# A two-layer graph network on one core: the edge network's first layer moved to the edge stage, and the attention's queries kept as three 2-byte parts

**Trace summary.** One profiled execution on the slowest core, in us unless ns is written; L12 is line 12 of the kernel. 1 busy time (PEld: TensorE's weight loads), 2 busy tenths in 40 slices (PEclk: granted clock), 3 DMA queues, 4 the chain that ended last, 5 costly groups with the idle time before them and its releaser, 6 DMA issues. The chain is left out here.

```text
span 4564.1 us, 65938 instructions
## 1 busy us (share of the span) xinstructions
PE 4076.8 (89%) x16821; PEld 2284.3 (50%) x16821; DVE 3406.7 (75%) x9321; ACT 2709.6 (59%) x7220; POOL 2830.7 (62%) x2744
## 2 busy tenths in 40 slices
PE   7999969999999989699667988888989999999967
PEld 3456635555555545466454444444445555555543
DVE  8523349999999978577637888888888888888873
ACT  3222238888888831233446777777777777777720
POOL 3777767777777721033406777877778777777700
PEclk9999989999999999899888999999999999999988
DMA  5351138888888822467658999999999899898853
GB/s 185 117 185 54 47 131 259 254 253 253 255 258 255 249 95 63 163 200 227 224 205 253 225 228 220 223 223 224 221 228 221 212 218 223 216 215 211 182 176 131
DMA packets 368713, 910.66 MB, mean 200 GB/s; under 512 B 60879, under 2 KB 113086, under 8 KB 368089
## 3 DMA queue, kind: packets, MB, share of 16 engines
q0 software_dynamic: 209424, 663.87, 56.1%
q1 hardware_dynamic: 148287, 222.61, 14.8%
q10 hardware_dynamic: 10650, 20.19, 1.2%
HBM read 679.00 MB, written 227.92 MB: 199 GB/s over the span
## 5 line engine op out<-in xcount | busy, mean ns | idle before, releaser
L2197 POOL DMA_INDIRECT mid_acc<-m_out,m_il x416 | 693.7, 1668 | 143.8 <-issue 112.1
L2593 PE MATMUL m_pws<-m_w_s,m_hid 32*128 32x512 f32 x832 | 471.2, 647 | 146.7 <-DVE m_msg L2273 126.7
L2187 POOL DMA_INDIRECT m_drow<-mid_drow,m_ig x416 | 420.6, 1011 | 277.5 <-issue 113.3
L878 POOL DMA_INDIRECT s_kv<-mid_kv_rows,keep_slot x440 | 423.6, 963 | 189.0 <-PE s_pm L1105 125.8
L418 POOL DMA_INDIRECT mid_slots<-sort_rec,f_row x416 | 422.1, 1015 | 141.5 <-issue 96.3
L1105 PE MATMUL s_pm<-s_kv,keep_free 128*128 128x260 f32 x1760 | 466.3, 388 | 47.9 <-ACT s_kv L1022 38.9
L2601 PE MATMUL m_pm<-m_msg,m_same 128*128 128x512 f32 x832 | 487.1, 668 | 8.3 <-ACT m_out L2423 7.8
L2486 PEld LDWEIGHTS m_pip<-keep_ident,m_drow 128*128 128x128 f32 x2496 | 364.3, 202 | 242.8 <-issue 201.2
L2187 POOL DMA_INDIRECT m_srow<-mid_srow,m_ig x416 | 402.8, 968 | 126.9 <-issue 122.3
L2594 PE MATMUL m_pwf<-m_w_f,m_hid_f 32*128 32x512 f32 x832 | 476.6, 654 | 0.0
L1086 PE MATMUL s_pq<-queries_q,s_sameT 128*128 x880 | 464.7, 610 | 0.5 <-DVE s_kv L909 0.4
(11 more groups left out here) (399 smaller groups left out, 8613.5 us busy)
## 6 DMA issues: line engine op xcount, KB each, us to landing
mid_ys<-e_y SPq DMA_DIRECT2D x57, 256.0 KB, 3.5
e_line<-in_src_lines POOLq DMA_DIRECT2D x52, 256.0 KB
m_line<-in_src_lines SPq DMA_DIRECT2D x104, 128.0 KB, 6.0
m_xT<-mid_xhT SPq DMA_DIRECT2D x100, 128.0 KB, 6.1
g_a<-mid_acc SPq DMA_DIRECT2D x50, 256.0 KB, 3.5
keep_w<-in_w SPq DMA_DIRECT2D x16, 512.0 KB, 8.8
s_kv<-mid_kv_rows,keep_slot POOLq DMA_INDIRECT x440, 5.2
mid_slots<-sort_rec,f_row POOLq DMA_INDIRECT x416, 2.1
```

The lines of the kernel that those rows point to most:

```text
L878: pool.indirect_dma_start(kv[:, t % R, :], None, io["kv_rows"], bass.IndirectOffsetOnAxis(ap=keep.slot[:, t, 0:1], axis=0),).then_inc(s_g[ ...
L2187: pool.indirect_dma_start(row, None, table, bass.IndirectOffsetOnAxis(ap=ig[:, n, t:t + 1], axis=0),).then_inc(s_g[t % S], 16)
L2197: pool.indirect_dma_start(io["acc1"][k % NACC], bass.IndirectOffsetOnAxis(ap=il[:, t:t + 1], axis=0), out[:, k % R, :], None, compute_op=A ...
L2593: pe.matmul(pws[k % 2][:], hid[lanes, par, :], w_s2[lanes, :], start=True, stop=True)
```

**Old kernel.**

- Median of three runs: 4549.26 us
- The profiled execution's own time: 4566.09 us
- Its span: 4564.1 us
- TensorE busy, share of the span: 89%
- VectorE busy: 75%
- GpSimd busy: 62%
- ScalarE busy: 59%
- Granted TensorE clock, mean: 0.951
- Bytes moved: 910.66 MB, mean 200 GB/s

**Task.**

```python
att = einsum('mhd,mhd->mh', Q[receivers], K[senders]) / sqrt(64)
att = exp(att + 3.0 - att.max());  att = att / segment_sum(att, receivers)[receivers]
agg = segment_sum(att[..., None] * V[senders], receivers)
```

```python
w = ssp(edge_attr @ W_f1) @ W_f2 * (ssp(s0 @ W_s1) @ W_s2)     # ssp(x) = softplus(x) - log 2
out0 = w1 * x0e * sh0 + w4 * einsum('eum,em->eu', x1e, sh1) / sqrt(3)
out1 = w2 * x0e * sh1 + w3 * x1e * sh0
out = segment_sum(edge_feat, edge_dst)
```

**Modification.**

1. The front reads the queries one node tile at a time (`queries(n)`, 25 DMAs of 256 KB, into the free buffer `xh`). ScalarE copies a tile to 2-byte floats (`part(n, 0)`, the high part), VectorE subtracts it (`rest`), ScalarE copies the rest (`part(n, 1)`, the middle part), VectorE subtracts again and writes the low part (`low_part`). The three parts sum to the float32 query exactly.
2. In the attention `expand` makes three 2-byte products that accumulate in the same PSUM bank, in place of one float32 product. `sameT` is 2-byte too.
3. The first layer leaves the attention. In the edge stage `hidden` makes it, 128 columns at a time, beside the other hidden sums in a bank of twice the width; `soften` and `hid` there work on 256 columns. The attributes are read there, and `hid_f` is gone.
4. R is 12 and LEAD 4 in the attention; `line` has two buffers in place of four.
5. In the edge stage `away_from` writes into `same` directly, so it waits for the sums of two groups ago, which before only `equals` did, three steps later.
6. The loops of the front's mixer on ScalarE and SyncE are written out; some buffers of the front lie elsewhere.

```diff
@@ front0, SyncE @@
-                for i in range(NB):
-                    queries(i)
-                with sp.Fori(1, NT // 2) as i:
-                    for k in range(2):
-                        node_tile(2 * i + k, k)
-                node_tile(NT - 1, 0)
+                queries(0)
+                queries(1)
+                for b in range(2, NT):
+                    node_tile(b, b % 2)
+                    queries(b)
@@ front0, VectorE @@
+                def rest(n):
+                    vec.wait_ge(s_high, n + 1)
+                    vec.tensor_tensor(xh[:, n % 2, :], xh[:, n % 2, :], keep.Q[:, n, 0, :], ALU.subtract).then_inc(s_rest, 1)
+
+                def low_part(n):
+                    vec.wait_ge(s_middle, n + 1)
+                    vec.tensor_tensor(keep.Qlow[:, n, :], xh[:, n % 2, :], keep.Q[:, n, 1, :], ALU.subtract).then_inc(s_low, 1)
+
                 def mix(b):
                     mix_sums(b)
+                    rest(b)
                     mix_values(b)
+                    low_part(b)
                     mix_elu(b, isinstance(b, int) and b == NT - 1)
@@ front0, ScalarE @@
+                def part(n, k):
+                    if k == 0:
+                        act.wait_ge(s_q_in[n % 2], 16 * (n // 2 + 1))
+                    else:
+                        act.wait_ge(s_rest, n + 1)
+                    act.activation(keep.Q[:, n, k, :], xh[:, n % 2, :], ACT.Copy).then_inc((s_high, s_middle)[k], 1)
+
                 def mix(b):
+                    part(b, 0)
                     for k in range(2):
+                        if k == 1:
+                            part(b, 1)
@@ attend0 @@
-        R, NL, T, VH = 14, 4, 3, H // 2
-        MESSAGE, SUM, ADD, LEAD = 7, 8, 9, 5
+        R, NL, T, VH = 12, 2, 3, H // 2
+        MESSAGE, SUM, ADD, LEAD = 7, 8, 9, 4
@@ attend0, VectorE @@
-                    if (i := step(t, 8)) is not None:
-                        vec.wait_ge(s_soft, 3 * (i + 1))
-                        need(vec, s_out[i % 2], 16 * (i // 2))
-                        vec.scalar_tensor_tensor(hid[:, i % 2, :], pre[:], 0.0, soft, ALU.max, ALU.add).then_inc(s_hid, 1)
@@ attend0, TensorE @@
-                    pe.matmul(pq[t % 2][:], sameT[:, t // 4 % T, P * (t % 4):P * (t % 4 + 1)], keep.Q[:, node, :],
-                              start=True, stop=True).then_inc(s_mm, 1)
+                    mine = sameT[:, t // 4 % T, P * (t % 4):P * (t % 4 + 1)]
+                    for k in range(2):
+                        pe.matmul(pq[t % 2][:], mine, keep.Q[:, node, k, :], start=k == 0, stop=False)
+                    pe.matmul(pq[t % 2][:], mine, keep.Qlow[:, node, :], start=False, stop=True).then_inc(s_mm, 1)
...
-                    if (i := step(t, 2)) is not None:
-                        first_layer(i, q)
-                        layers += 1
@@ edges1 @@
-        soft, hid = s.sb("soft", [P, P]), s.sb("hid", [P, 2, P])
+        soft, hid = s.sb("soft", [P, 2 * P]), s.sb("hid", [P, 2, 2 * P])
@@ edges1, SyncE @@
-                def hidden_in(b):
+                def attributes(b):
 
-                    need(sp, s_wm, EU * (b - 1))
-                    sp.dma_start(hid_f[:, b % 2, :], io["hid_f"][b]).then_inc(s_hf[b % 2], 16)
+                    need(sp, s_h, EU // B * (b - 1))
+                    sp.dma_start(attr[:, b % 2, :], io["attr"][b]).then_inc(s_attr[b % 2], 16)
@@ edges1, ScalarE, away_from and equals @@
-                        need(act, s_same, q - 1)
-                    ins = act.activation(away[:, q % 2, a, :], line[:, q % G, a, :], ACT.Abs, bias=keep.src[:, B * q + a:B * q + a + 1],
+                        need(act, s_seg, B * (q - 1))
+                    ins = act.activation(same[:, q % 2, a, :], line[:, q % G, a, :], ACT.Abs, bias=keep.src[:, B * q + a:B * q + a + 1],
                                          scale=-1.0)
@@ edges1, TensorE, hidden and weights @@
                     q = 4 * b + k // B
+                    need(pe, s_hid, q)
+                    pe.wait_ge(s_attr[b % 2], 16 * (b // 2 + 1))
+                    for n in range(B):
+                        rows = slice(HID * n, HID * (n + 1))
+                        pe.matmul(ph[rows, P:2 * P], w_f1[rows, :], attr[rows, b % 2, P * (k // B):P * (k // B + 1)], start=True, stop=True)
                     pe.wait_ge(s_ipT, q + 1)
...
-                    pe.matmul(pwf[k % 2][:], hid_f[turned, b % 2, cols], w_f2[turned, :], start=True, stop=True).then_inc(s_wm, 1)
+                    pe.matmul(pwf[k % 2][:], hid[turned, par, P:2 * P], w_f2[turned, :], start=True, stop=True).then_inc(s_wm, 1)
```

More of the change, by code:

```diff
@@ L657, in mix @@
                     act.dma_start(io["qT"][b], y[:, 0, :]).then_inc(s_q, 16)
-                mix(0)
-                with act.Fori(1, NT - 1) as b:
+                act.wait_ge(s_k, STEPS)
+                for b in range(NT - 1):
                     mix(b)
@@ L820, in attend0 @@
             "distances", "same", "first_heads", "last_heads", "sums", "added"))
-        s_wf1, s_pf, s_pre, s_soft, s_hid = (s.sem(n) for n in ("hidden_weights", "hidden_sums", "hidden_copied", "soft_steps", "hidden"))
-        s_attr, s_out = ([s.sem(f"{n}{k}") for k in range(2)] for n in ("attributes", "hidden_out"))
-        STEP = 16
-        def step(t, late):
-            i, k = divmod(t - late, STEP)
-            return i if k == 0 and 0 <= i < EB else None
         def scores(t):
@@ L845, in _ @@
                 lines = io["loc_l"].rearrange("(q a) p -> q (a p)", a=4)
-                def attributes(i):
-                    need(sp, s_pf, i - 1)
-                    sp.dma_start(attr[:, i % 2, :], io["attr"][i]).then_inc(s_attr[i % 2], 16)
-                def hidden_out(i):
-                    sp.wait_ge(s_hid, i + 1)
-                    sp.dma_start(io["hid_f"][i], hid[:, i % 2, :]).then_inc(s_out[i % 2], 16)
                 def line_in(q):
@@ L857, in line_in @@
                     sp.dma_start(line[:, q % NL, :], lines[q:q + 1, :]).then_inc(s_line[q % NL], 16)
-                for q in range(NL):
+                for q in range(G):
                     line_in(q)
-                for j in range(4):
-                    sp.dma_start(w_f1[HID * j:HID * (j + 1), :], io["w_f1"][:, :]).then_inc(s_wf1, 16)
-                attributes(0)
-                attributes(1)
-                for q in range(NL, G):
-                    line_in(q)
-                    if (i := step(4 * (q - NL), 0)) is not None and i + 2 < EB:
-                        attributes(i + 2)
-                    if (i := step(4 * (q - NL), 16)) is not None:
-                        hidden_out(i)
-                for k in range(2):
-                    sp.wait_ge(s_out[k], 16 * (EB // 2))
             @block.gpsimd
@@ L1056, in _ @@
                             equals(q)
-                    for n in range(4):
-                        if (i := step(t, 3 + n)) is not None:
-                            soften(i, n)
             @block.tensor
@@ L1063, in _ @@
                 pe.wait_ge(s_const, 2)
-                layers = 0
-                def first_layer(i, g):
-                    if i == 0:
-                        pe.wait_ge(s_wf1, 64)
-                    pe.wait_ge(s_attr[i % 2], 16 * (i // 2 + 1))
-                    need(pe, s_pre, i)
-                    need(pe, s_low, g)
-                    for k in range(4):
-                        rows = slice(HID * k, HID * (k + 1))
-                        ins = pe.matmul(pz[rows, :], w_f1[rows, :], attr[rows, i % 2, :], start=True, stop=True)
-                    ins.then_inc(s_pf, 1)
                 def spread(q):
@@ L2937, in program @@
                     keep.sort.tiles, keep.sort.reached = (early.enter_context(nc.sbuf_tensor(f"sort_{n}", [NT, ST], F32)) for n in ("tiles", "reached"))
-                keep.Q = s1.sb("q", [P, NT, D])
+                keep.Q = s1.sb("q", [P, NT, 2, D], BF16)
+                keep.tables = Kept()
+                with ExitStack() as early:
+                    keep.tables.bias, keep.tables.xn, keep.tables.xnT, keep.tables.xhT, keep.tables.rows = (
+                        early.enter_context(nc.sbuf_tensor(f"tables_{n}", [P, k, w], F32)) for n, k, w in (
+                            ("bias", 3, D), ("xn", 2, D), ("xnT", 3, D), ("xhT", 2, D), ("rows", 3, ACCW)))
+                keep.Qlow = s1.sb("q_low", [P, NT, D], BF16)
                 run(front0)
@@ L3057 @@
     "drow": [NP, DW],
-    "hid_f": [EB, P, D],
 }
```

73 lines of the change are left out of this document (28 added, 45 removed).

**Effect.** Run time went down by 1.3%.

The changed kernel takes **4499.49 us** (median of 3 runs, 4487.24 to 4500.53) against 4549.26 before: a ratio of 0.9872, 95% interval 0.9843 to 0.9901, so 50 us less in the medians, and 45 to 71 by the interval. Forecast were 4482 us and 67 us less (0.9853), inside that interval. The profiled execution took 4487.24 us for a span of 4484.5, against 4566.09 and 4564.1 before: 79 us less, more than the medians differ by.

A forecast was written before the change was run, and what follows sets the result against it. A closed loop bounds the attention (shift, exponentials, message, sums, spread, expand, product, shift); GpSimd's issue of indirect DMAs sets the edge stage. Terms -29-1-43+2+1+3 = -67 us off 4549 give 4482 us, range 4440 to 4540.

The forecast's parts named there:

- First layer: In the attention, moving the first layer out saves 1.13 us for each of 26 parts, 29 us less.
- Passes: In the attention, three 2-byte products for one float32 product save 0.39 us per group, 43 us less.
- The part of 0.09: In the attention, 0.09 us gained per group between `spread` and `expand`, where 4-byte weights had still to be loaded.
- The upper bound, 0.58: In the attention, the most the three products could gain per group, 0.58 us, where VectorE has no wait left.
- Ring and lead: In the attention, with ring 12 and lead 4 only the latest gathers come too late: 2 us, bounds 0 and 15.
- Front: In the front, query parts are hidden by scatters and TensorE's idle time; `low_part` in the last tile adds 1 us.
- Edge stage: In the edge stage, the moved first layer and the wait of `away_from` add 3 us, bounds -5 and 101.
- (1): In the attention, the three 2-byte products give nothing: 4525 us, chance 0.10.
- (2): In the attention, the products give all that VectorE leaves, 63 us in place of 43: 4462 us, chance 0.08.
- (3): In the attention, TensorE's clock falls; with every tenth group hit it costs 58 us: 4540 us, chance 0.07.
- (4): In the attention, gathers land later than 7.2 us after issue; at 8.4 the loss is 131: 4613 us, chance 0.04.
- (5): In the edge stage, the longer chain to `hid` holds GpSimd's gathers; all 101 us on the path: 4580 us, chance 0.05.

The follow-up runs named there:

- the swap on ScalarE: The changed kernel with ScalarE's message of a group's third step put ahead of the exponentials: 4476.03 us, ratio 0.9811 to the kernel before.
- messages first and two passes: The changed kernel with ScalarE's messages ahead of its exponentials and the low part left out of the product: 4472.06 us, ratio 0.9822.

**Why the prediction was right, and where its terms were off.**

**First layer, 26 x 1.13 = 29 us.** Right in mechanism and size: 29.0 measured alone, and groups of 9.05 us are down from about two for each part to two in all.

**Passes, 109 x 0.39 = 43 us.** The mechanism was right, the size too large. The part of 0.30, from 0.22 us per pass, was measured exactly: the period fell from 8.52 to 8.22, and a pass more adds 0.21. The part of 0.09, "from `spread` to `expand`", never came: I had put the 0.32 us down to the loading of 4-byte weights, and it stands with 2-byte ones, with and without address instructions. The wide weights did cost time there, but inside the product, and the 0.30 already holds it. Behind `spread` the first of the pair's two instructions takes 0.697 us, elsewhere 0.592; that is why the pair took 1.12 there and 1.02 with most other tiles. The first pass behind `spread` takes 0.390, elsewhere 0.379. So of the 0.30 (from 0.96 to 0.66 us between the first start behind `spread` and the sums) 0.09 are the weights and 0.21 the rest, and the prediction counted 0.09 for the weights a second time, in the distance from `spread`. The step that failed is that choice, worth 109 x 0.09 = 10 us. The measured term is 34. The upper bound, 0.58, could not be had by the passes alone, but the rest of VectorE's wait was there to be taken: the swap on ScalarE took 0.23 of the 0.28 left.

**Ring and lead, 2 us.** No cost was measured. The term was small, but the reckoning under it (issued 7.2 us ahead of need, landing after 5.2) was needed, since at lead 3 the cost is 35 us.

**Front, 1 us.** 2.8 us in the profiled execution: 0.60 of `low_part`, as counted; 0.9 and 1.2 in the two sets of eight products, which ran at a lower clock than before, behind 31.09 us of idle time of TensorE against 28.47. With ring 11 the first set took 4.55 us behind 33.66 idle, so the length of the idle time does not decide it, and these 2.1 us are not shown to be the change's. The chain of waits of the prediction had no term for them. The start of the attention gave 1.8 back, 1 was forecast. One profile does not hold these few us: the last of the 416 scatters starts between 625.6 and 632.0 us in the ten kernels that make the parts and between 623.6 and 628.2 in the four that do not, and the end of the front follows it. The term may be some us larger than 2.8; no run takes the parts out alone.

**Edge stage, 3 us.** Within the 1884 to 1903 us of all runs; doubling the suspected cost moved it by 0.7. (TensorE's work before is 4.27 us per tile by its sum; the 4.24 beside it is a slip that changes nothing.) GpSimd's wait for the hidden sums, 12.6 us in 216 tiles before, is 5.7 in 218 now.

```profile
L2142 POOL DMA_INDIRECT m_drow<-mid_drow,m_ig x218 | 218.7, 1003 | 70.9 <-issue 58.8 <-PE m_ph L2544 5.7 <-DMA mid_acc<-m_out,m_il 4.9
```

This is not the change's either: in the same 1000 us it is 1.8 with the first layer moved alone and 13.0 with messages first and two passes, with the same edge stage.

**The sum** with measured terms is -29 - 2 - 34 + 0 + 3 + 0 = -62 us, a ratio of 0.9864. The timed runs give 0.9872 (0.9843 to 0.9901). That interval, 26 us wide, holds both 62 and the forecast's 67, so it is the profiles and not the time that tell the two apart. That the forecast lies in the interval is therefore no proof of its terms: 5 us of it were not there. The profiled execution fell by 79 us, which is the 62 and the edge stage's 18, and no term foresaw those.

**Rivals.** (1) that passes give nothing and (2) that they give all that VectorE leaves are both out by the series 8.00, 8.22, 8.43 and by the wait of 0.28 left; (2) named the next bound well. (3), the clock: granted 0.98 or 0.99 in the attention of every kernel read here, with TensorE's share down to 78% in the one with two passes and a later mask. In the changed kernel the share fell to 88% and not, as reckoned, to 82%. The rule of the Trainium skill, "TensorE: Matmul & The Clock Gate", section "A second HAM failure mode: psum-queue depth-cycling", that the prediction weighed did not show in the attention, where the clock stayed at 0.99. (4), the ring, is out at lead 4 and real at lead 3. (5), the edge stage, is out for TensorE's part by the doubled products, and for the rest by a span of 1884.3 us; ScalarE's wider steps and `away_from` were not tested alone.

**What to carry to other kernels.**

When no engine is full, find the closed chain of waits and price each change by what lies on it: four tiles' products became shorter here, and only one per group counted, but that one in full. Test a link by adding to it as well as by taking away; taking away can run into the next bound (here VectorE's mask beside GpSimd's message) and look like a link that is worth nothing. In such a loop, look for work that stands ahead of or behind a link only by program order: two lines swapped on ScalarE gave 23.5 us of the attention, two thirds of what three queries' parts in 2 bytes gave.

**What the runs showed of the hardware that I had not expected.**

- A small VectorE operation with two SBUF operands (128x32, 0.18 us) took 0.38 us when it started beside a GpSimd operation of 0.62 us, and ended 0.06 us after it; moved behind it, it took 0.18 again. So a shift of 0.2 us in the phase of two engines can undo a saving of that size.
- The first pass starts 0.31 to 0.32 us after `spread`, while a pass follows a pass after 0.22, whether the weights are 4 or 2 bytes wide and the address fixed or made at run time. The width of the weights shows in the first instruction behind `spread` instead: with 4-byte ones 0.697 us against 0.592 elsewhere, and with 2-byte ones 0.390 against 0.379.
- At the end of the front, behind some 30 us in which TensorE had nothing, the same eight products of 128x129 took 1.13 us in some kernels (granted clock 1.00 over these 1.13 us in the kernel before) and 2.06 us at 0.50 in others, and the length of the idle time does not say which. For that alone the next stage can start 1 or 2 us later.
